# Inverse norms of q and k in two half-size rounds per group, and an earlier place for a group's first unit vectors

### What does this kernel compute?

```
x = x + attn(layernorm(x));  x = x + ffn(layernorm(x))
attn: x = rmsnorm(x) * norm_w;  q, k, v = x @ Wq, x @ Wkv
      q = q / max(|q|, 1e-12) * (q_gamma + 1) * 8     # per head and token; k the same
      sim = tanh(q @ k.T / 50) * 50 / 8;  out = softmax(sim) @ v @ Wo
ffn:  h = gelu(x @ bin(w1).T + b1);  out = h @ bin(w2).T + b2
```

### What was edited?

The four ss jobs of a group are split into two rounds of two, each with its own rows in DRAM, a packed tile half as wide (64 columns in place of 128) and its own eight Newton operations. The round of ss 0 and ss 3 (pairs 0, 1, 6 and 7) has them at slot 3, place 5, the round of ss 1 and ss 2 (pairs 2 to 5) at slot 6, place 3, as all of them before. SyncE packs the first round between the loads of norms for pairs 5 and 6, and loads the next group's norms of pair 0 before it packs the second round. The unit vectors of the next group's pair 0 go from place 4 of slot 7 to its place 0.

```diff
@@ -56,15 +56,15 @@
     (0, 5): ["reciprocal1"],
     (1, 5): ["divide2"],
     (2, 1): ["divide3", "stats"],
-    (3, 5): ["apply"],
+    (3, 5): ["norms0", "apply"],
     (4, 5): ["reciprocal0"],
     (5, 1): ["ln2_apply"],
     (5, 5): ["divide0"],
     (6, 2): ["divide1"],
-    (6, 3): ["norms"],
+    (6, 3): ["norms1"],
 }
 
-UNITS_AT = (0, 0, 0, 0, 0, 0, 0, 4)
+UNITS_AT = (0, 0, 0, 0, 0, 0, 0, 0)
 LN1_POWER_AT, LN2_POWER_AT = 3, 4
 BY_SCALAR = ("qk", "v", "h")
...
-def norm_round(group, pair):
-
-    return 0 if isinstance(group, int) and group == 0 and pair < EARLY_PAIRS else group + 1
-
-
-def norm_row(t, e):
-
-    return NORM_ROWS // 4 * (t % 4) + 2 * (t // 4) + e
+def sum_place(i, group):
+
+    turn = (SS_FIRST if group == 0 else SS_ORDER).index(i)
+    return 2 * group + turn // 2, turn % 2
+
+
+def norm_row(t, place, e):
+
+    return NORM_ROWS // 4 * (t % 4) + 2 * place + e
...
-            def pack_sums(r, parity, last_ss):
+            def pack_sums(r, last_ss):
 
                 taken(sp, last_ss)
                 rows = NORM_ROWS // 4
                 for c in range(4):
-                    sp.dma_start(sum_rows[parity, c * rows:(c + 1) * rows, :], sumsq[32 * c:32 * c + rows, :])\
+                    sp.dma_start(sum_rows[r % 2, c * rows:(c + 1) * rows, :], sumsq[32 * c:32 * c + rows, :])\
                         .then_inc(sums_out, 16)
                 sp.wait_ge(sums_out, r * 64 + 64)
-                sp.dma_start(packed[:, :], sum_rows[parity].rearrange("r (b q) -> (r b) q", q=PACKED))\
+                sp.dma_start(packed[:, :], sum_rows[r % 2].rearrange("r (b q) -> (r b) q", q=PACKED))\
                     .then_inc(sums_packed, 16)
 
-            def norms_to_dram(r, parity):
+            def norms_to_dram(r):
 
                 sp.wait_ge(rnorm_steps, r * NEWTON_STEPS + NEWTON_STEPS)
-                sp.dma_start(norm_rows[parity].rearrange("r (b q) -> (r b) q", q=PACKED), rnorm[:, :])\
+                sp.dma_start(norm_rows[r % 4].rearrange("r (b q) -> (r b) q", q=PACKED), rnorm[:, :])\
                     .then_inc(norms_out, 16)
 
-            def load_norms(g, j, parity):
-
-                r = norm_round(g, j)
-                if j == 0 or isinstance(g, int) and g == 0 and j == EARLY_PAIRS:
-                    sp.wait_ge(norms_out, r * 16 + 16)
-                if j and not (isinstance(g, int) and g == 0 and j < 2):
+            def load_norms(g, j):
+
+                r, place = sum_place(j // 2, g)
+                sp.wait_ge(norms_out, r * 16 + 16)
+                if g or j >= 2:
 
                     sp.wait_ge(units_ready, g * PAIRS + (j if j == PAIRS - 1 else j - 1))
                 for e in range(2):
-                    row = norm_row(2 * j, e)
-                    rows = norm_rows[0 if isinstance(r, int) and r == 0 else parity, row:row + NORM_ROWS // 4 + 1:NORM_ROWS // 4, :]
+                    row = norm_row(2 * j, place, e)
+                    rows = norm_rows[r % 4, row:row + NORM_ROWS // 4 + 1:NORM_ROWS // 4, :]
                     sp.dma_start(norms[j % 2][e * DH:(e + 1) * DH, :, :], rows.partition_broadcast(DH))\
                         .then_inc(norms_loaded[j % 2], 16)
...
-                load_norms(g, 2, 1 - b)
-                load_norms(g, 3, 1 - b)
-                if isinstance(g, int) and g == 0:
-                    norms_to_dram(1, 1)
+                load_norms(g, 2)
+                load_norms(g, 3)
+                if g == 0:
+                    norms_to_dram(1)
                 if fin:
                     dens_to_dram(g - 1, 1 - b, 1)
                     load_dens(g - 1, 1 - b, 2)
                     load_dens(g - 1, 1 - b, 3)
-                load_norms(g, 4, 1 - b)
-                load_norms(g, 5, 1 - b)
-                load_norms(g, 6, 1 - b)
+                load_norms(g, 4)
+                load_norms(g, 5)
+                if prep:
+                    pack_sums(2 * g + 2, job_of(g, "ss", SS_ORDER[1], prep, fin))
+                load_norms(g, 6)
+                if prep:
+                    norms_to_dram(2 * g + 2)
                 dens_to_dram(g, b, 0)
                 load_dens(g, b, 0)
                 load_dens(g, b, 1)
-                load_norms(g, 7, 1 - b)
+                load_norms(g, 7)
                 if prep:
-                    pack_sums(g + 2, b, job_of(g, "ss", SS_ORDER[-1], prep, fin))
-                    norms_to_dram(g + 2, b)
-                    load_norms(g + 1, 0, b)
-                    load_norms(g + 1, 1, b)
+                    load_norms(g + 1, 0)
+                    pack_sums(2 * g + 3, job_of(g, "ss", SS_ORDER[3], prep, fin))
+                    load_norms(g + 1, 1)
+                    norms_to_dram(2 * g + 3)
...
-                        mm = nc.tensor.matmul(bank[32 * c:32 * c + 32, :], sum_sel[i],
+                        mm = nc.tensor.matmul(bank[32 * c:32 * c + 32, :], sum_sel[quad % 2],
...
-                    if i == 0 and not (isinstance(group, int) and group == 0):
-
-                        dve.wait_ge(sums_out, group * 64 + 64)
-                    if i == 3 and isinstance(group, int) and group == 0:
-
-                        dve.wait_ge(sums_out, 64)
-                    if i == 0:
+                    r, place = sum_place(i, group)
+                    if place == 0:
+                        if r:
+
+                            dve.wait_ge(sums_out, r * 64)
                         last = nc.vector.tensor_scalar(sumsq[:, :], bank, floor, None, ALU.max)
                     else:
...
-                                inverse_norms(g + 2)
+                                inverse_norms(2 * g + 2 + step)
```

More of the change, by code:

```diff
@@ L119 @@
 assert SS_FIRST[-1] == SS_ORDER[-1] == 2 and SS_FIRST[0] == SS_ORDER[0] == 0
-EARLY_PAIRS = 4
 class Job:
@@ L161 @@
 RAW_SINGLE = 12
-NORM_ROWS = 2 * QKT
+NORM_ROWS = QKT
 PACKED = NORM_ROWS * TOK // P
-SUM_SEL, DEN_SEL = 32 + 6, 32 + 7
+SUM_SEL, DEN_SEL = 32 + 2, 32 + 7
 def raw_place(t, parity):
     return t if t < RAW_SINGLE else t + 4 * parity
-def norm_round(group, pair):
-    return 0 if isinstance(group, int) and group == 0 and pair < EARLY_PAIRS else group + 1
-def norm_row(t, e):
-    return NORM_ROWS // 4 * (t % 4) + 2 * (t // 4) + e
+def sum_place(i, group):
[3 more added lines that the diff above has]
+    return NORM_ROWS // 4 * (t % 4) + 2 * place + e
 def build(nc, x, wq, wkv, wo, w1, w2, vectors, sel32, out):
@@ L200, in build @@
         ident = consts[:, 0:P]
-        sum_sel = [consts[:, P + 6 - 2 * i:P + 38 - 2 * i] for i in range(4)]
+        sum_sel = [consts[:, P + 2 - 2 * i:P + 34 - 2 * i] for i in range(2)]
         den_sel = [consts[:, P + SUM_SEL + 7 - j:P + SUM_SEL + 39 - j] for j in range(PAIRS)]
@@ L254, in build @@
         sum_rows = nc.dram_tensor("sum_rows", (2, NORM_ROWS, TOK), f32, kind="Internal").ap()
-        norm_rows = nc.dram_tensor("norm_rows", (2, NORM_ROWS, TOK), f32, kind="Internal").ap()
+        norm_rows = nc.dram_tensor("norm_rows", (4, NORM_ROWS, TOK), f32, kind="Internal").ap()
         den_rows = nc.dram_tensor("den_rows", (2, 2, PAIRS, 2, SEQ), f32, kind="Internal").ap()
@@ L398, in first @@
                 load_x(1)
[L399 to L403, removed]
+                pack_sums(0, first_job("ss", SS_FIRST[1]))
+                norms_to_dram(0)
+                load_norms(0, 0)
+                load_norms(0, 1)
+                pack_sums(1, first_job("ss", SS_FIRST[3]))
             def store(g):
@@ L1039, in constants @@
     for e in range(2):
-        s32[e * DH:(e + 1) * DH, P:P + SUM_SEL] = (np.arange(SUM_SEL) - 6) % 8 == e
+        s32[e * DH:(e + 1) * DH, P:P + SUM_SEL] = (np.arange(SUM_SEL) - 2) % 4 == e
     s32[:, P + SUM_SEL:] = np.arange(DEN_SEL) % 8 == 7
```

### What does the profiler show before the change?

One profiled execution on the slowest core, in us unless ns is written; L12 is line 12 of the kernel. 1 busy time (PEld: TensorE's weight loads), 2 busy tenths in 40 slices (PEclk: granted clock), 3 DMA queues, 4 the chain that ended last, 5 costly groups with the idle time before them and its releaser, 6 DMA issues.

```text
span 1263.8 us, 20527 instructions
## 1 busy us (share of the span) xinstructions
PE 1166.2 (92%) x7560; PEld 572.4 (45%) x7560; DVE 670.0 (53%) x952; ACT 919.0 (73%) x1251; POOL 440.6 (35%) x551
## 2 busy tenths in 40 slices
PE   5796999999999998989999998999999999999775
PEld 1343444444444544444445444444544444454432
DVE  3455465654646464564755546474554647545532
ACT  6695788687777867768786876878687788767440
POOL 0243343324334332524324243432424343233410
PEclk9997999999999998999999999999999999999887
DMA  3424335251433524245262334526243452524330
GB/s 107 101 71 104 84 86 149 55 144 55 129 85 91 143 55 124 56 102 132 57 160 68 100 83 99 134 56 160 63 105 84 99 135 58 151 68 104 91 81 8
DMA packets 81984, 121.18 MB, mean 96 GB/s; under 512 B 8768, under 2 KB 39872, under 8 KB 81888
## 3 DMA queue, kind: packets, MB, share of 16 engines
q1 hardware_dynamic: 81072, 119.09, 37.1%
q10 hardware_dynamic: 816, 0.80, 0.2%
HBM read 112.90 MB, written 6.95 MB: 95 GB/s over the span
## 4 chain that ended last, share of the span: by engine, by line
PE 61%; DMA 17%; DVE 13%; SPq 5%; issue 2%; ACT 1%; POOL 0%; DVEq 0%; ACTq 0%; POOLq 0%
PE score L714 14%; PE work L671 12%; PE work L651 12%; DMA norms<-norm_rows 12%; PE work L632 8%; PE work L656 5%; PE den_ps L730 4%; PE work L662 3%; DVE units L893 3%; DMA norm_rows<-rnorm 2%; SPq L392 2%; DVE rden L876 2%; DVE o_sb L901 2%; DMA den_rows<-rden 2%; DVE rnorm L844 1%
## 5 line engine op out<-in xcount | busy, mean ns | idle before, releaser
L496 POOL TENSOR_TENSOR key_sums<-probs 128x512 f32<-128x512 f32 x256 | 358.5, 1422 | 604.6 <-ACT probs L599 603.4
L594 ACT ACTIVATE probs<-score 128x1024 f32<-128x1024 f32 x256 | 259.6, 1029 | 136.6 <-PE score L714 136.6
L714 PE MATMUL score<-units 64*128 64x256 f32 x2048 | 270.6, 406 | 32.4 <-DVE units L893 32.2
L599 ACT ACTIVATE probs<-probs 128x1024 f32<-128x1024 f32 x256 | 258.6, 1073 | 0.2
L542 ACT ACTIVATE squares<-work 128x512 f32<-128x512 f32 x256 | 155.1, 606 | 139.8 <-PE work L651 137.4
L671 PE MATMUL work<-probs,v_sb 128*64 128x256 f32 x2048 | 249.5, 386 | 0.5 <-ACT raw L563 0.5
L714 PEld LDWEIGHTS score<-units 64*128 64x128 f32 x2048 | 196.5, 195 | 110.4 <-issue 52.6
L893 DVE TENSOR_TENSOR units<-raw,norms 128x1024 f32<-128x1024 f32 x128 | 176.5, 1379 | 73.3 <-DMA norms<-norm_rows 72.6
L671 PEld LDWEIGHTS work<-probs,v_sb 128*64 128x64 f32 x2048 | 135.8, 137 | 115.5 <-issue 59.1
L927 DVE COPY o_sb<-work 128x512 f32<-128x512 f32 x128 | 88.2, 689 | 172.3 <-PE work L671 172.1
L632 PE MATMUL work<-o_sb,wo_sb 128*128 128x512 f32 x240 | 106.0, 594 | 0.0
(11 more groups left out here) (87 smaller groups left out, 1072.1 us busy)
## 6 DMA issues: line engine op xcount, KB each, us to landing
norms<-norm_rows SPq DMA_DIRECT2D x256, 256.0 KB, 5.1
dens<-den_rows SPq DMA_DIRECT2D x128, 256.0 KB, 4.6
x_in<-in_tokens_dram SPq DMA_DIRECT2D x16, 256.0 KB, 3.7
residual<-in_tokens_dram SPq DMA_DIRECT2D x16, 256.0 KB, 3.0
out_dram<-out_sb SPq DMA_DIRECT2D x16, 256.0 KB, 2.2
den_rows<-rden SPq DMA_DIRECT2D x128, 4.0 KB
sum_rows<-sumsq SPq DMA_DIRECT2D x68, 16.0 KB
packed<-sum_rows SPq DMA_DIRECT2D x17, 64.0 KB, 1.8
```

Of the source, the lines that this page charges most:

```text
L496: nc.gpsimd.tensor_tensor(key_sums[b][:, s, :, :], tiles[:, :, 0, :], tiles[:, :, 1, :], ALU.add)\
L594: nc.scalar.activation(probs[j % 2][s][:, :], score[:, s, :], ACT.Tanh, scale=1.0 / SOFTCLAMP).then_inc(scores_taken, 1)
L599: nc.scalar.activation(probs[j % 2][s][:, :], probs[j % 2][s][:, :], ACT.Exp, scale=SOFTCLAMP * DH ** -0.5).then_inc(probs_ready, 1)
L714: mm = nc.tensor.matmul(score[:, s, c:c + SEQ], keys, units[j % 2][own, 0, s * SEQ:(s + 1) * SEQ], start=True, stop=True)
```

### How fast was the old version?

| what | value |
|---|---|
| time, median of 3 runs | 1263.54 us (1258.88 to 1264.08) |
| profiled execution, its own time | 1265.63 us |
| its span in the profile | 1263.8 us |
| TensorE matmul busy | 1166.2 us (92%) |
| ScalarE busy | 919.0 us (73%) |
| VectorE busy | 670.0 us (53%) |
| GpSimd busy | 440.6 us (35%) |
| granted TensorE clock, mean | 0.972 |
| chain that ended last | PE 61%, DMA 17%, DVE 13%, SyncE's queue 5% |
| DMA norms<-norm_rows (256 KB each, two per pair) | 256 issues, 5.1 us median to landing |

### Faster or slower?

Change in run time: -2.6%.

The changed kernel takes 1228.89 us (median of 4 runs, 1227.29 to 1229.98) against 1262.8 us before (4 runs, 1258.88 to 1264.08): a ratio of 0.9742, 95% interval 0.9718 to 0.9766, about 33 us less. The profiled span falls from 1263.8 to 1226.8 us, by 37.0 us.

What follows compares the result with a forecast made beforehand. The prediction took TensorE to bound the kernel, busy for 92% of the span. From 1262.8 us before, up to 43 us of gain less 13 us of cost led to 1234 us, range 1220 to 1254 us.

Steps and rivals of the forecast that it cites:

- the gain: At the passage between groups: up to 43 us, from 32.2 us of waiting and some 11 us of slower scores.
- the cost: In slots 5 to 7 and at the passage from the first group: 13 us taken off in all.
- the wait of the scores for unit vectors: At the passage between groups: 16 waits, 32.2 us in all, should nearly vanish with pair 0's norms made earlier.
- half of the passages pay 1.5 us for a lower clock: Scores after a long wait take 3.53 us against 2.00 us; at half of 15 passages, another 11 us or so.
- eight Newton operations: Added in slot 3, where VectorE has idle time: some 2.3 us of VectorE per group.
- one more load of norms in front of the second round's sums of squares: In slots 5 to 7: the second round's sums queue behind it, some 3 us, using up nearly all the slack.
- the unit vectors in front of y: In slot 7: about 1.2 us, with the taking of pv 6, before y; some groups pay a microsecond.
- the passage out of the first group, with its shorter slots: At the passage from the first group: it pays more than the microsecond of some other groups; no separate size given.

### Why was the prediction right, and which term was mis-sized?

The forecast was 1234 us, in a range from 1220 to 1254 us; the kernel took 1228.89 us against 1262.8 us.

The main cause is that the norms of a group's first pair of heads are on the chip before the passage from the group before (the point in the loop at which one group's scores follow the last of another), so that TensorE's scores no longer wait for them. In the trace this wait falls from 32.2 to 5.8 us, and TensorE's busy time by another 10.9 us, mainly since the scores that ran at a lower granted clock behind the wait (at six of 15 passages, 3.53 to 3.79 us and not 2.00 us) now run at full speed, but for the first passage (2.96 us). These two make 37.3 us, and the span fell by 37.0 us.

That the forecast came so near is in part luck. Of its terms, the gain was put 6 us too high (43 us, where 37.3 us came) and the cost 13 us too high; the two errors point opposite ways.

What makes up the gain was taken apart on the chip, against 1259.63 us for the kernel before:

- Two rounds of half the size, with the norms of pair 0 held back until the second round had landed and the unit vectors at their old place, took 1254.87 us: some 5 us. At seven of the 15 passages the scores then waited no longer than with the next step.
- The norms of pair 0 loaded early, from the first round, with the unit vectors still at the old place, took 1238.8 us: 16 us more, the largest step; the passage out of the first group alone waited 0.97 us and not 6.57 us.
- The unit vectors moved ahead as well, the full change: 1228.89 us beside 1262.8 us for the kernel before, 10 to 11 us more (ratio 0.9742 against 0.9828). At the old place, the multiplication that makes them ran beside an addition of GpSimd and took 2.15 us and not 1.23 us, and the scores waited some 0.82 us in nearly every group, 13.0 us at the 15 passages.
- The place without the early norms, in the kernel before, took 1323.56 us: VectorE stood at norms that had not landed (6.67 us in the group looked at), and y, the output of the feed-forward network, which stands behind them in VectorE's program, came late. The place is worth something only once the norms are early.

Point by point:

- That the wait of the scores for unit vectors should nearly vanish held for the passages: the 27.7 us there are gone. The 43 us to be had counted 4.5 us too many: the 32.2 us of waiting hold a 16th wait, inside the last group, which this change does not shorten (4.5 us before and 5.5 us after). Pair 0's norms were made 25 us earlier against the scores, where some thirty were forecast.
- That half of the passages pay 1.5 us for a lower clock, some 11 us, held: six paid 10.1 us in all, and the first still pays 1.0 us.
- That eight Newton operations (the inverse square root) in slot 3 fall into idle time of VectorE and take 2.3 us held: they take 2.0 us there (578.50 to 580.51 us in one group). VectorE is busy 11.9 us longer in the whole run, and TensorE's waits show no cost of this size: 1.7 us for outputs taken late ahead of the feed-forward network's first product, 0.7 us before.
- That one more load of norms in front of the second round's sums of squares, and the unit vectors in front of y, would cost 13 us in all was the mis-sized term: it cost next to nothing. The load does delay the sums, by 2.1 us where some 3 us were estimated: with it put behind the sums, the packed load was issued 4.7 us after them and not 6.8 us. But that kernel took 1228.11 us, the same. The prediction counted the delay from the issue of the packed load straight to Newton's end. In the traces the delay is lost on the way: Newton's steps that begin beside GpSimd's additions take up to 1.26 us, and the short ones (0.23 us each at half the width, 0.29 us before) follow when the addition ends, whenever the packed load came. Newton ended 5.3 us ahead of y (medians of 14 groups), 5.55 us with the load put behind the sums, and 5.0 us in the kernel before. That the additions are what holds Newton was not tried by a run. The unit vectors then fill a hole ahead of VectorE's copy of pair 6's output, in which it had been idle (1.46 us in the group of before, 0.32 us after), and the 2.93 us of idle time ahead of y were not touched.
- That the passage out of the first group, with its shorter slots, would pay more was right in kind and small: TensorE waits 3.85 us there for VectorE's copy ahead of x (3.27 us before), and no longer 6.17 us more for unit vectors.

### What carries over to other kernels?

Where an engine waits at each passage of a loop, and only a small part of the data is needed first, let that part have a round of its own, early, and only then move its consumer ahead: in an engine's fixed order an early place for an operation whose input is late stops everything behind it. A delay on the way into an engine costs only what is left when the engine's own earlier work has been counted; read where the last operation of the chain ends in the trace, not where its load is issued. Where a wait is followed by matmuls at a lower clock, it is worth more than its length.

### What did the runs show of the hardware?

A multiplication of VectorE with both inputs in SBUF (128x1024, f32) takes 1.23 us alone. Started at 617.11 us beside a GpSimd addition (616.91 to 618.17 us) it took 2.15 us, which is the 1.06 us until that addition ends and then 1.09 us. At 179.99 us, another passage of the same run, it took 2.06 us beside an addition that ended at 180.97 us: 0.98 us and then 1.08 us. The Trainium skill, "SBUF — State Buffer", section "Who interferes with whom", says that a VectorE instruction with two SBUF inputs contends with a GpSimd instruction that reads SBUF, and calls the port pair that they share an exclusive lock, where the order of issue decides which of the two blocks; the trace agrees, with 2.15 against 1.23 us for the one that started second.

The length of the wait just before does not alone decide the granted clock of the scores: in the kernel before they took 3.68 us after waiting 1.63 us, and 2.00 us after waiting 1.80 us at another passage; with the unit vectors late and the norms early they took 3.67 us at one passage after waiting 0.97 us. What else goes into it was not tried.
